# A linear-attention block on one core: the sum of keys taken earlier, the context copied by ScalarE, three query tiles turned ahead of the output weights

## The chip, the cores and the metric

One core of one Trainium2 chip. The time is the device time of one execution of the whole program in microseconds. A TensorE clock of 1.00 in the profile is 2.4 GHz, 0.50 is 1.2 GHz.

## The reference

The program is a model of two layers over 2048 tokens of 128 values. Layer 0 is a state-space mixer and a mixture of eight experts; layer 1 is an attention with positive features instead of a softmax over tokens, and again eight experts. The change touches the attention of layer 1 alone. There are 16 heads of 64 values, and 32 features a head, so 512 features a token.

```python
q, k, v = proj(Wq), proj(Wk), proj(Wv)          # [b, 16, n, 64]
qp = softmax_kernel(q, P, is_query=True)        # ratio * (exp(dd - diag - mx) + EPS), 32 features
kp = softmax_kernel(k, P, is_query=False)
k_cumsum = kp.sum(axis=-2)
D_inv = 1.0 / jnp.einsum('bhnm,bhm->bhn', qp, k_cumsum)
ctx = jnp.einsum('bhnm,bhne->bhme', kp, v)
out = jnp.einsum('bhme,bhnm,bhn->bhne', ctx, qp, D_inv)
return out.transpose(0, 2, 1, 3).reshape(b, n, H * DH) @ Wo + bo
```

The attention's result is scaled by ga and added to x, and a layer norm with shift and scale gives h, the input of the experts. All 2048 tokens share one sum of keys and one context.

## The kernel before, in words

x lies in SBUF as 128 channels by 2048 tokens, in 4 chunks of 512 tokens or 16 tiles of 128. The features of the queries (fq) and keys (fk), 16 tiles of 128 tokens by 512, and the input turned to tokens by channels (hx), are already in SBUF when `attention` (from line 1702) begins. Its instructions are written per engine in one block; each engine does its own in the written order, and counters (`wait_ge`, `then_inc`) tie them together.

The first half makes what all tokens share:

- DVE finds the maximum of the keys over all tokens (L1782 to L1788), ACT makes a weight a token from it, kw (L1949).
- ACT scales the 16 tiles of hx by kw (L1952), and then adds the small constant to the query features in four pieces (L1956, fq).
- DVE adds up the 16 tiles of fk, weighted, into two halves kacc (L1796, L1800). PE adds these over partitions with a matrix of ones (L1880) into bank 2, and ACT copies that to ksum (L1962).
- PE forms hx times fk over all 16 tiles into bank 1 (L1876): the product of input and key features. Each float32 product of 512 columns is two records of PE. ACT copies it with its constants to gt (L1959).
- PE multiplies it by the value weights, 8 pairs of heads, into bank 3 (L1884, ctx). DVE copies the diagonal blocks in four pieces of 64 partitions by 128 elements to ctxt (L1809), whose rest POOL set to zero (L1777). PE multiplies ctxt by the output weights into bank 4 (L1891), and ACT copies this to cwo (L1965). Then ACT adds a bias to all of x (L1966).

PE's written order is L1876, L1880, L1884, L1891; ACT's is fq, gt, ksum, cwo, bias; DVE's is kacc, the ctxt copies, the queries.

The second half goes over the query tiles in steps s, one tile a step, each engine with its own loop:

- DVE, two tiles at a time: `weigh` multiplies fq by ksum (L1819), `total` sums over each head (L1825), `invert` takes reciprocals (L1831); then, a tile at a time, `scaled` multiplies fq by them (L1837) into qs, a ring of four tiles. The first weigh, total and invert stand ahead of the loop; `weigh` waits for ksum (`ks_ready`).
- PE: `turn(t)` transposes tile t in four pieces (L1900) into one of three PSUM banks, `project(t)` multiplies the turned tile by cwo (L1912) into bank 3 or 4. In step s stand turn(s) and project(s - 1).
- ACT: `turned(t)` copies the turned tile to qt, a ring of four (L1972).
- Every fourth tile completes a chunk: DVE adds it to x (`add_x`, L1845, first in step 5), and mean, centring, square, variance, root, norm and modulation follow for it one step apart on PE, DVE and ACT (L219 to L256). PE turns h to rows and forms router logits (L284, L291), ACT copies both (L300, L305), and SP stores the rows.

SP loads the weights of the second experts at the beginning of the block. The experts' stage (from L544, L590) starts when all engines have left the block.

Of the kernel before, what the change touches and what calls it, by code (L numbers as in the profile page):

```python
# [12 lines left out]
ACT = mybir.ActivationFunctionType  # L13
# [3 lines left out]
P = 128  # L17
# [4 lines left out]
NT = T // P  # L22
# [9 lines left out]
NH, DH, M = 16, 64, 32  # L32
NP = NH // 2
# [4 lines left out]
RATIO = M ** -0.5  # L38


def build(nc, a, out):
    top = ExitStack()
    with top:
        def sb(name, shape, dt=F32, on=top, **kw):
            return on.enter_context(nc.sbuf_tensor(name, shape, dt, **kw))
# [17 lines left out]
        def bank(b, n=1):  # L63
            return PS[:, b * CH:(b + n) * CH]
# [10 lines left out]
        x = sb("x", [P, T])  # L75
# [5 lines left out]
        ones = sb("ones", [P, P])  # L81
# [1332 lines left out]
        wo = sb("wo", [P, NP, P], on=rw, side="right")  # L1414
# [287 lines left out]
        def attention(used_up):  # L1702
# [4 lines left out]
            with ctx:  # L1707
                G = FE // P
                RG, RS, RQ, RT = 4, 4, 3, 4
                km = sb("km", [P, 4], on=ctx)  # L1710
                kw = sb("kw", [P, NT], on=ctx)
# [69 lines left out]
                def _(dve):  # L1781
# [11 lines left out]
                    for t in range(NT):  # L1793
                        i = t % 2
# [3 lines left out]
                        else:  # L1798
                            dve.wait_ge(kacc_step, t - 1)
                            dve.scalar_tensor_tensor(kacc[:, i, :], fk[:, t, :], kw[:, t:t + 1], kacc[:, i, :],  # L1800
                                                     ALU.mult, ALU.add).then_inc(kacc_step, 1)
                    dve.wait_ge(ctxt_zero, 1)
                    dve.wait_ge(ctx_psum, 1)
                    for i in range(2):
                        half_p = slice(i * DH, (i + 1) * DH)
                        src = bank(CTX_BANK)[half_p].rearrange("p (a b m) -> p a b m", b=2, m=2 * M)
                        for b in range(2):
                            o = b * 2 * M + i * M
                            dve.tensor_copy(ctxt[half_p].rearrange("p (a b) f -> p a b f", b=2)[:, :, b, o:o + M],  # L1809
                                            src[:, :, b, i * M:(i + 1) * M]).then_inc(ctxt_ready, 1)  # L1810

                    def weigh(k):
# [55 lines left out]
                def _(pe):  # L1868
# [5 lines left out]
                    for t in range(NT):  # L1874
                        pe.wait_ge(hxw_ready, t + 1)
                        mm = pe.matmul(bank(GT_BANK), hx[:, t, :], fk[:, t, :], start=(t == 0), stop=(t == NT - 1))  # L1876
                    mm.then_inc(gt_psum, 1)
                    pe.wait_ge(kacc_step, NT)
                    for i in range(2):
                        mm = pe.matmul(bank(KS_BANK), ones[:], kacc[:, i, :], start=(i == 0), stop=(i == 1))  # L1880
                    mm.then_inc(ks_psum, 1)
                    pe.wait_ge(gt_ready, 1)
# [4 lines left out]
                    mm.then_inc(ctx_psum, 1)  # L1887
                    pe.wait_ge(ctxt_ready, 4)
                    for p in range(NP):
                        g = p // 2  # L1890
                        mm = pe.matmul(bank(CWO_BANK)[:, g * P:(g + 1) * P], ctxt[:, p, :], wo[:, p, :],  # L1891
                                       start=(p % 2 == 0), stop=(p % 2 == 1), skip_group_check=True)
                    mm.then_inc(cwo_psum, 1)

                    def turn(t):
                        pe.wait_ge(qs_ready, t + 1)
                        if t >= RQ:
                            pe.wait_ge(qt_ready, t - RQ + 1)
                        for g in range(G):
                            mm = pe.transpose(bank(Q_BANK + t % RQ)[:, g * P:(g + 1) * P],  # L1900
                                              qs[:, t % RS, g * P:(g + 1) * P], ident[:])
                        mm.then_inc(qt_psum, 1)

                    def project(t):
# [13 lines left out]
                    for s in range(LAST):  # L1918
                        if s < NT:
                            turn(s)  # L1920
# [26 lines left out]
                def _(act):  # L1947
# [6 lines left out]
                    for c in range(NC):  # L1954
                        q = fq[:, c * TPC:(c + 1) * TPC, :].rearrange("p a f -> p (a f)")
                        act.activation(q, q, ACT.Identity, bias=eps_q[:, 0:1]).then_inc(fq_ready, 1)  # L1956
                    act.wait_ge(gt_psum, 1)
                    act.wait_ge(hsum_ready, 1)
                    act.activation(gt[:], bank(GT_BANK), ACT.Identity, bias=hsum[:, 2:3],  # L1959
                                   scale=RATIO).then_inc(gt_ready, 1)  # L1960
                    act.wait_ge(ks_psum, 1)
                    act.activation(ksum[:], bank(KS_BANK), ACT.Identity, bias=eps_q[:, 1:2],  # L1962
                                   scale=RATIO).then_inc(ks_ready, 1)
                    act.wait_ge(cwo_psum, 1)
                    act.activation(cwo[:].rearrange("p g d -> p (g d)"), bank(CWO_BANK), ACT.Copy).then_inc(cwo_ready, 1)  # L1965
                    act.activation(x[:], x[:], ACT.Identity, bias=ga_bo[:]).then_inc(x1_biased, 1)  # L1966

                    def turned(t):
                        act.wait_ge(qt_psum, t + 1)
                        if t >= RT and t % TPC == 0:  # L1970
                            act.wait_ge(o1_ready, t // TPC)
                        act.activation(qt[:, t % RT], bank(Q_BANK + t % RQ).rearrange("p (g t) -> p g t", g=G),  # L1972
                                       ACT.Copy).then_inc(qt_ready, 1)

                    for s in range(LAST):
                        if s < NT:
                            turned(s)
# [107 lines left out]
```

## Time and profile before

| | us |
|---|---|
| Median of 3 runs | 770.11 |
| Lowest and highest of them | 766.36, 773.18 |
| The profiled execution's own time | 772.1 |
| Its span | 770.0 |
| Attention block in it | 548.6 to 625.8 |
| TensorE, mean granted clock | 0.895 |

The span is the time from the first to the last instruction of the profiled execution; its own time is 2.1 us more. Engines are PE (TensorE's products), PEld (its weight loads), DVE (VectorE), ACT (ScalarE), POOL (GpSimd) and SP. All moments are microseconds from the span's start.

### The profile page before, as it was taken

What the parts mean: (1) busy time and instruction counts of PE and PEld (TensorE: products, weight loads), DVE (VectorE), ACT (ScalarE), POOL (GpSimd) and SP (SyncE); (2) the same over time, 40 slices, a digit from 0 to 9 for tenths busy, and PEclk for the clock granted to TensorE, in tenths of its full rate; (3) what the DMA queues carried; (4) which work ended last, traced back from release to release, by engine and by line L of the source; (5) the groups of instructions that cost most, each with busy time, mean ns of one, the idle gap of its engine ahead of it and who ended that gap; (6) DMA issues with size and microseconds to landing.
All of it is one profiled execution on the core that took longest, in us unless ns stands there. A gap on an engine that the chain in (4) does not pass through costs nothing. (4 is left out here: it accounts for less than half of the span.)

```text
span 770.0 us, 8289 instructions
## 1 busy us (share of the span) xinstructions
PE 560.8 (73%) x2334; PEld 355.8 (46%) x2334; DVE 507.4 (66%) x739; ACT 361.9 (47%) x661; POOL 423.5 (55%) x341
## 2 busy tenths in 40 slices
PE   6682577776777684189999779999488834777775
PEld 3230122222222233166677657768247723666665
DVE  2586999999999993734444427989849656333331
ACT  3787544455554633134444226678542532434430
POOL 1053699998998981147777404467100002677770
PEclk9797699999999998579999969999698975999997
DMA  4000645423335313911111220000400010111115
GB/s 126 0 11 3 137 103 113 111 96 110 109 103 117 99 52 110 336 35 49 52 50 52 79 62 1 0 1 1 158 6 1 15 41 21 42 52 50 55 48 169
DMA packets 43977, 53.44 MB, mean 69 GB/s; under 512 B 6304, under 2 KB 28896, under 8 KB 43552
## 3 DMA queue, kind: packets, MB, share of 16 engines
q1 hardware_dynamic: 38944, 42.70, 19.9%
q0 software_dynamic: 4992, 10.23, 4.3%
q8 instruction: 21, 0.34, 0.2%
q14 instruction: 20, 0.16, 0.1%
HBM read 44.39 MB, written 8.52 MB: 69 GB/s over the span
## 5 line engine op out<-in xcount | busy, mean ns | idle before, releaser
L1135 PE MATMUL PS<-prod,ident 128*128 128x512 f32 x256 | 132.7, 648 | 39.7 <-POOL prod L1300 34.8
L1300 POOL TENSOR_TENSOR prod<-st,cs 128x1024 f32<-128x1024 f32 x64 | 149.3, 2359 | 14.2 <-DVE st L1346 14.0
L1346 DVE TENSOR_TENSOR_SCAN st<-PS,st,db 128x1024 f32<-128x1024 f32 x64 | 147.9, 2338 | 0.0
L1248 ACT ACTIVATE PS<-delta,a_neg 128x512 f32<-128x512 f32 (+1 forms) x128 | 83.1, 681 | 85.1 <-DVE st L1346 85.0
L558 POOL DMA_INDIRECT xb_f<-h_rows_f,src_f x78 | 75.7, 971 | 57.7 <-DVE src_f L658 34.5
L460 PE MATMUL PS<-expert_w,xt_f 128*128 x312 | 103.3, 456 | 0.1
L566 POOL DMA_INDIRECT y_rows_f<-ob_f,dest_f x78 | 77.1, 989 | 44.2 <-DVE ob_f L686 25.6
L1135 PEld LDWEIGHTS PS<-prod,ident 128*128 128x128 f32 x256 | 48.7, 202 | 108.7 <-POOL prod L1300 62.0
L681 DVE TENSOR_TENSOR hid_f<-sg_f,PS 128x352 f32<-128x352 f32 (+1 forms) x78 | 36.8, 471 | 68.8 <-PE PS L460 52.4
L519 ACT ACTIVATE sg_f<-PS 128x352 f32<-128x352 f32 (+1 forms) x78 | 33.0, 423 | 97.6 <-PE PS L460 97.6
L1632 POOL TENSOR_TENSOR half<-sq 128x512 f32<-128x512 f32 x32 | 41.3, 1295 | 55.5 <-ACT sq L1583 54.4
L460 PEld LDWEIGHTS PS<-expert_w,xt_f 128*128 128x128 f32 x312 | 55.7, 199 | 15.2 <-issue 1.8
L477 PE MATMUL PS<-expert_w,hidt_f 128*128 x390 | 57.0, 277 | 1.6 <-DVE ob_f L686 1.6
L1327 DVE TENSOR_TENSOR db<-u,PS 128x1024 f32<-128x1024 f32 x44 | 52.9, 1202 | 5.2 <-PE PS L1127 5.2
L453 PE MATMUL PS<-ident,xb_f 128*128 128x128 f32 x78 | 25.2, 324 | 39.6 <-DMA xb_f<-h_rows_f,src_f 31.7
L544 POOL MEMSET cum_f<- 128x1 f32 x2 | 0.2, 98 | 93.0 <-POOLq L1707 76.3
L477 PEld LDWEIGHTS PS<-expert_w,hidt_f 128*128 128x128 f32 x390 | 50.1, 193 | 2.3 <-issue 2.3
L526 ACT ACTIVATE hidt_f<-PS 128x384 f32<-128x384 f32 (+1 forms) x78 | 34.1, 437 | 30.0 <-PE PS L468 30.0
L1288 POOL TENSOR_TENSOR db<-u,bb 128x1024 f32<-128x1024 f32 x20 | 47.2, 2360 | 0.0
L674 DVE COPY xt_f<-PS 128x128 f32<-128x128 f32 x78 | 22.5, 288 | 37.1 <-PE PS L453 36.8
L1583 ACT ACTIVATE sq<-PS 128x1024 f32<-128x1024 f32 x32 | 32.8, 1024 | 25.1 <-PE PS L72 24.9
L686 DVE COPY ob_f<-PS 128x128 f32<-128x128 f32 x78 | 22.8, 292 | 27.3 <-PE PS L477 27.3
(286 smaller groups left out, 1045.5 us busy)
## 6 DMA issues: line engine op xcount, KB each, us to landing
cs<-bc_rows SPq DMA_DIRECT2D x64, 256.0 KB, 3.5
bb<-bc_rows SPq DMA_DIRECT2D x20, 256.0 KB, 4.4
expert_w<-in_w SPq DMA_DIRECT2D x2, 1408.0 KB, 8.0
expert_w<-in_w SPq DMA_DIRECT2D x4, 512.0 KB, 9.0
yb<-y_rows_f SPq DMA_DIRECT2D x8, 256.0 KB, 3.2
expert_w<-in_w SPq DMA_DIRECT2D x2, 1024.0 KB, 5.9
yb_f<-y_rows_f SPq DMA_DIRECT2D x8, 256.0 KB, 5.0
xb_f<-h_rows_f,src_f POOLq DMA_INDIRECT x78, 2.5
```

Source lines behind the costliest of these rows:

```text
L460: pe.matmul(bank(GU_BANK + b % RH * 2 + j)[:, 0:width], xt[:, b % RT, :], w[:, ds(expert[b], width)], start=True, stop=True).then_inc(done, 1)
L477: mm = pe.matmul(bank(OUT_BANK)[:, 0:P], hidt[:, b % RH, k * P:(k + 1) * P], w2[:, ds(expert[b] + k * P, P)], start=(k == 0), stop=(k == K ...
L558: pool.indirect_dma_start(xb[:, b % RX, :], None, h_rows, bass.IndirectOffsetOnAxis(ap=src[:, b:b + 1], axis=0)).then_inc(gathered[b % RX] ...
L566: pool.indirect_dma_start(y_rows, bass.IndirectOffsetOnAxis(ap=dest[:, b:b + 1], axis=0), ob[:, b, :], None).then_inc(scattered, 16)
L681: dve.tensor_tensor(hid[:, b % RH, 0:width], sg[:, b % RH, :], bank(GU_BANK + b % RH * 2 + 1)[:, 0:width], ALU.mult).then_inc(hid_ready, 1)
L1135: mm = pe.matmul(bank(Y_BANK + j), ident[:], prod[:, n % RP, j, :], start=(n == 0), stop=(n == NS - 1))
L1248: act.activation(bank(DA_BANK + (n % RA) * HV + j)[:, j:], delta[:, j, c * CH + j:(c + 1) * CH], ACT.Exp, scale=a_neg[:, j, n:n + 1]).then ...
L1288: pool.tensor_tensor(db[:, n % RB], u[:, :, c * CH:(c + 1) * CH], bb[:, g % RBB, :].unsqueeze(1).broadcast_to([P, HV, CH]), ALU.mult).then ...
L1300: pool.tensor_tensor(prod[:, n % RP], st[:, n], cs[:, n % RC, :].unsqueeze(1).broadcast_to([P, HV, CH]), ALU.mult).then_inc(prod_ready, 1)
L1327: dve.tensor_tensor(db[:, n % RB], u[:, :, c * CH:(c + 1) * CH], bank(B_BANK).unsqueeze(1).broadcast_to([P, HV, CH]), ALU.mult).then_inc(d ...
L1346: dve.tensor_tensor_scan(st[:, n].rearrange("p j t -> p (j t)"), bank(DA_BANK + (n % RA) * HV, HV), db[:, n % RB].rearrange("p j t -> p (j ...
L1632: pool.tensor_tensor(half[:, s], sq[:, s, :, 0:DH // 2], sq[:, s, :, DH // 2:DH], ALU.add).then_inc(half_ready[s], 1)
```

## The change

In the first half, PE makes the sum of keys (L1880) behind the context product's tile 9 instead of behind tile 15, and waits there for all 16 steps of kacc. ACT adds the bias to x right behind fq, then copies ksum, then gt. The four ctxt copies go from DVE to ACT, behind gt, so that DVE goes from kacc straight to the queries. On PE the turns of tiles 0, 1 and 2 stand between the ctx products and the cwo products; on ACT their copies stand between the ctxt copies and cwo's. The loops leave those three tiles out, and are otherwise as they were.

```diff
@@ -1707,6 +1707,9 @@
             with ctx:
                 G = FE // P
                 RG, RS, RQ, RT = 4, 4, 3, 4
+
+
+                KEYS_AT, AHEAD = 9, 3
                 km = sb("km", [P, 4], on=ctx)
                 kw = sb("kw", [P, NT], on=ctx)
                 hsum = sb("hsum", [P, 3], on=ctx)
@@ -1799,16 +1802,6 @@
                             dve.wait_ge(kacc_step, t - 1)
                             dve.scalar_tensor_tensor(kacc[:, i, :], fk[:, t, :], kw[:, t:t + 1], kacc[:, i, :],
                                                      ALU.mult, ALU.add).then_inc(kacc_step, 1)
-                    dve.wait_ge(ctxt_zero, 1)
-                    dve.wait_ge(ctx_psum, 1)
-                    for i in range(2):
-                        half_p = slice(i * DH, (i + 1) * DH)
-                        src = bank(CTX_BANK)[half_p].rearrange("p (a b m) -> p a b m", b=2, m=2 * M)
-                        for b in range(2):
-                            o = b * 2 * M + i * M
-                            dve.tensor_copy(ctxt[half_p].rearrange("p (a b) f -> p a b f", b=2)[:, :, b, o:o + M],
-                                            src[:, :, b, i * M:(i + 1) * M]).then_inc(ctxt_ready, 1)
-
                     def weigh(k):
 
                         if k == 0:
@@ -1873,24 +1866,19 @@
                               start=True, stop=True).then_inc(km_b, 1)
                     for t in range(NT):
                         pe.wait_ge(hxw_ready, t + 1)
-                        mm = pe.matmul(bank(GT_BANK), hx[:, t, :], fk[:, t, :], start=(t == 0), stop=(t == NT - 1))
-                    mm.then_inc(gt_psum, 1)
-                    pe.wait_ge(kacc_step, NT)
-                    for i in range(2):
-                        mm = pe.matmul(bank(KS_BANK), ones[:], kacc[:, i, :], start=(i == 0), stop=(i == 1))
-                    mm.then_inc(ks_psum, 1)
+                        gt_mm = pe.matmul(bank(GT_BANK), hx[:, t, :], fk[:, t, :], start=(t == 0), stop=(t == NT - 1))
+                        if t == KEYS_AT:
+                            pe.wait_ge(kacc_step, NT)
+                            for i in range(2):
+                                mm = pe.matmul(bank(KS_BANK), ones[:], kacc[:, i, :], start=(i == 0), stop=(i == 1))
+                            mm.then_inc(ks_psum, 1)
+                    gt_mm.then_inc(gt_psum, 1)
                     pe.wait_ge(gt_ready, 1)
                     for p in range(NP):
                         mm = pe.matmul(bank(CTX_BANK)[:, p * 2 * M:(p + 1) * 2 * M], wv[:, p * P:(p + 1) * P],
                                        gt[:, p * 2 * M:(p + 1) * 2 * M], start=True, stop=True,
                                        skip_group_check=True)
                     mm.then_inc(ctx_psum, 1)
-                    pe.wait_ge(ctxt_ready, 4)
-                    for p in range(NP):
-                        g = p // 2
-                        mm = pe.matmul(bank(CWO_BANK)[:, g * P:(g + 1) * P], ctxt[:, p, :], wo[:, p, :],
-                                       start=(p % 2 == 0), stop=(p % 2 == 1), skip_group_check=True)
-                    mm.then_inc(cwo_psum, 1)
 
                     def turn(t):
                         pe.wait_ge(qs_ready, t + 1)
@@ -1900,6 +1888,15 @@
                             mm = pe.transpose(bank(Q_BANK + t % RQ)[:, g * P:(g + 1) * P],
                                               qs[:, t % RS, g * P:(g + 1) * P], ident[:])
                         mm.then_inc(qt_psum, 1)
+
+                    for t in range(AHEAD):
+                        turn(t)
+                    pe.wait_ge(ctxt_ready, 4)
+                    for p in range(NP):
+                        g = p // 2
+                        mm = pe.matmul(bank(CWO_BANK)[:, g * P:(g + 1) * P], ctxt[:, p, :], wo[:, p, :],
+                                       start=(p % 2 == 0), stop=(p % 2 == 1), skip_group_check=True)
+                    mm.then_inc(cwo_psum, 1)
 
                     def project(t):
                         c, i = divmod(t, TPC)
@@ -1916,7 +1913,7 @@
                             mm.then_inc(o1_ready, 1)
 
                     for s in range(LAST):
-                        if s < NT:
+                        if AHEAD <= s < NT:
                             turn(s)
                         if 1 <= s <= NT:
                             project(s - 1)
@@ -1954,17 +1951,14 @@
                     for c in range(NC):
                         q = fq[:, c * TPC:(c + 1) * TPC, :].rearrange("p a f -> p (a f)")
                         act.activation(q, q, ACT.Identity, bias=eps_q[:, 0:1]).then_inc(fq_ready, 1)
+                    act.activation(x[:], x[:], ACT.Identity, bias=ga_bo[:]).then_inc(x1_biased, 1)
+                    act.wait_ge(ks_psum, 1)
+                    act.activation(ksum[:], bank(KS_BANK), ACT.Identity, bias=eps_q[:, 1:2],
+                                   scale=RATIO).then_inc(ks_ready, 1)
                     act.wait_ge(gt_psum, 1)
                     act.wait_ge(hsum_ready, 1)
                     act.activation(gt[:], bank(GT_BANK), ACT.Identity, bias=hsum[:, 2:3],
                                    scale=RATIO).then_inc(gt_ready, 1)
-                    act.wait_ge(ks_psum, 1)
-                    act.activation(ksum[:], bank(KS_BANK), ACT.Identity, bias=eps_q[:, 1:2],
-                                   scale=RATIO).then_inc(ks_ready, 1)
-                    act.wait_ge(cwo_psum, 1)
-                    act.activation(cwo[:].rearrange("p g d -> p (g d)"), bank(CWO_BANK), ACT.Copy).then_inc(cwo_ready, 1)
-                    act.activation(x[:], x[:], ACT.Identity, bias=ga_bo[:]).then_inc(x1_biased, 1)
-
                     def turned(t):
                         act.wait_ge(qt_psum, t + 1)
                         if t >= RT and t % TPC == 0:
@@ -1972,8 +1966,22 @@
                         act.activation(qt[:, t % RT], bank(Q_BANK + t % RQ).rearrange("p (g t) -> p g t", g=G),
                                        ACT.Copy).then_inc(qt_ready, 1)
 
+                    act.wait_ge(ctxt_zero, 1)
+                    act.wait_ge(ctx_psum, 1)
+                    for i in range(2):
+                        half_p = slice(i * DH, (i + 1) * DH)
+                        src = bank(CTX_BANK)[half_p].rearrange("p (a b m) -> p a b m", b=2, m=2 * M)
+                        for b in range(2):
+                            o = b * 2 * M + i * M
+                            act.activation(ctxt[half_p].rearrange("p (a b) f -> p a b f", b=2)[:, :, b, o:o + M],
+                                           src[:, :, b, i * M:(i + 1) * M], ACT.Copy).then_inc(ctxt_ready, 1)
+                    for t in range(AHEAD):
+                        turned(t)
+                    act.wait_ge(cwo_psum, 1)
+                    act.activation(cwo[:].rearrange("p g d -> p (g d)"), bank(CWO_BANK), ACT.Copy).then_inc(cwo_ready, 1)
+
                     for s in range(LAST):
-                        if s < NT:
+                        if AHEAD <= s < NT:
                             turned(s)
                         if chunk_at(s, SQUARE) is not None:
                             norm.square(act, chunk_at(s, SQUARE))
```

## Rows read from the trace of the kernel before

**Rows 1.** The page, part 1: busy time, share of the span, instructions.

```profile
PE 560.8 (73%) x2334; PEld 355.8 (46%) x2334; DVE 507.4 (66%) x739; ACT 361.9 (47%) x661; POOL 423.5 (55%) x341
```

**Rows 2.** Timeline of PE: start, duration, line, count; idle before and its releaser.

```profile
552.11 16.61 PE L1876 MATMUL PS<-fk,hx 128*128 128x512 f32 x32 [1.38 <-ACT hx L1952]
568.55 1.88 PE L1880 MATMUL PS<-kacc,ones 128*128 128x512 f32 x4
570.27 1.90 PE L1884 MATMUL PS<-gt,wv 128*128 128x64 f32 x16
573.34 2.05 PE L1891 MATMUL PS<-wo,ctxt 128*128 128x128 f32 x16 [1.18 <-DVE ctxt L1809]
577.91 1.11 PE L1900 MATMUL PS<-ident,qs 128*128 128x128 f32 x4 [2.52 <-DVE qs L1837]
...
583.11 1.81 PE L1912 MATMUL PS<-qt,cwo 128*128 128x128 f32 x8
...
585.19 1.06 PE L1912 MATMUL PS<-qt,cwo 128*128 128x128 f32 x8
586.09 0.60 PE L1900 MATMUL PS<-ident,qs 128*128 128x128 f32 x4
586.52 1.06 PE L1912 MATMUL PS<-qt,cwo 128*128 128x128 f32 x8
```

**Rows 3.** Timeline of DVE, same columns.

```profile
552.45 9.36 DVE L1800 SCALAR_TENSOR_TENSOR kacc<-fk,kw,kacc 128x512 f32<-128x512 f32 x14
572.27 1.01 DVE L1809 COPY ctxt<-PS 64x128 f32<-64x128 f32 x4 [10.46 <-PE PS L1884]
573.31 1.23 DVE L1819 TENSOR_TENSOR qk<-fq,ksum 128x1024 f32<-128x1024 f32 x1
...
577.17 0.68 DVE L1837 TENSOR_TENSOR qs<-fq,den 128x512 f32<-128x512 f32 x1
...
580.84 0.68 DVE L1837 TENSOR_TENSOR qs<-fq,den 128x512 f32<-128x512 f32 x1
...
586.83 0.34 DVE L1831 RECIPROCAL den<-den 128x32 f32<-128x32 f32 x1
587.62 0.75 DVE L1845 SCALAR_TENSOR_TENSOR x<-PS,mod,x 128x512 f32<-128x512 f32 x1 [0.45 <-PE PS L1912]
```

**Rows 4.** Timeline of ACT, same columns.

```profile
551.65 4.79 ACT L1952 ACTIVATE hx<-hx,kw 128x128 f32<-128x128 f32 x16
556.34 7.67 ACT L1956 ACTIVATE fq<-fq,eps_q 128x2048 f32<-128x2048 f32 x4
568.75 0.69 ACT L1959 ACTIVATE gt<-PS,hsum 128x512 f32<-128x512 f32 x1 [4.74 <-PE PS L1876]
570.47 0.69 ACT L1962 ACTIVATE ksum<-PS,eps_q 128x512 f32<-128x512 f32 x1 [1.03 <-PE PS L1880]
575.42 0.60 ACT L1965 ACTIVATE cwo<-PS 128x512 f32<-128x512 f32 x1 [4.27 <-PE PS L1891]
575.92 1.99 ACT L1966 ACTIVATE x<-x,ga_bo 128x2048 f32<-128x2048 f32 x1
...
614.14 0.19 ACT L305 ACTIVATE lg<-PS 128x32 f32<-128x32 f32 x1
```

**Rows 5.** Busy us by stage: PE, PEld, DVE, ACT, POOL, clock, DMA, GB/s.

```profile
573.30:587.60 14.30, 11.13 (x70) 10.54 (x71) 13.79 (x18) 4.87 (x6) 0.00 (x0) 0.76 0.00 1
...
588.28:608.70 20.42, 16.18 (x111) 13.04 (x112) 19.31 (x28) 7.74 (x14) 0.00 (x0) 1.00 0.00 0
608.70:625.85 17.15, 13.58 (x90) 10.29 (x88) 4.02 (x6) 11.23 (x22) 0.01 (x1) 0.99 0.17 47
```

**Rows 6.** The same columns around the fall of the granted clock.

```profile
557.20:577.80 20.60, 17.01 (x63) 9.32 (x61) 10.01 (x17) 10.56 (x8) 0.00 (x0) 1.00 0.08 20
577.80:584.40 6.60, 5.88 (x27) 5.48 (x28) 6.60 (x10) 1.90 (x4) 0.00 (x0) 0.50 0.01 2
```

**Rows 7.** Timeline of DVE at the start of the experts' stage.

```profile
625.89 0.29 DVE L590 TENSOR_TENSOR lg<-lg,rb 128x128 f32<-128x128 f32 x1 [3.91 <-PEq L1707]
```

## The prediction

> **What bounds the kernel now.** I read the page first, then the busy time of each engine by stage, then the timelines of PE, DVE and ACT through the attention block, from the weighing of the keys to the last store. The page says only that no engine bounds the whole: PE is busy 73% and DVE 66% of the span [rows 1]. So what counts is which wait ends last in the stretch that the change touches, 548.6 to 625.8 us.
>
> That stretch has three parts. Until 561.8 DVE sums the keys (kacc), until 564.0 ACT scales hx and adds the constant to the queries, and until 568.72 PE forms the context's product: 32 passes, two for each of 16 tiles [rows 2 to 4]. Then everything hangs on a relay: PE's product, ACT's gt (568.75), PE's ctx products (570.27), DVE's four copies (572.27), PE's cwo products (573.34), ACT's cwo copy (575.42). Only behind the four copies may DVE weigh queries, at 573.31, although the sum of keys had been in SBUF since 570.47 + 0.69 = 571.16. DVE stood idle 10.46 us before the copies; that is the wait to watch [rows 3]. From 573.3 to 587.6 DVE is the bound: 13.79 of 14.30 us busy, and it stays so until 608.7, 19.31 of 20.42 us; only then is it PE, 13.58 of 17.15 us against DVE's 4.02 [rows 5]. TensorE's granted clock was 1.00 (2.4 GHz) until 577.8, and 0.50 (1.2 GHz) for the 6.6 us from there [rows 6], then full again (four turns take 1.11 us at 577.91 and 0.60 at 586.09 [rows 2]); PE had been idle for 2.5 us before it fell. In the kernel before that costs little: the first add of a chunk (x, L1845) waits only 0.45 us for PE, behind a DVE that had been working all the time [rows 3].
>
> **The sum of keys moves ahead of the last six tiles.** No instruction is added. Pass to pass PE takes 0.43 us at the full clock, from the key products' (1.88 - 0.59)/3 [rows 2]. The tenth tile (t = 9) ends six tiles, 12 passes, before the product's end: 568.72 - 12 x 0.43 = 563.56. DVE's last key step ends at 552.45 + 9.36 = 561.81 [rows 3], 1.75 us before, so PE's new wait costs nothing. Its cover is thin only if PE gets its full clock sooner than at 557.2; a microsecond of wait there would delay the relay by as much. Behind the waiting key products stand six tiles of the context's product, and ACT's gt. The four key passes end at 563.56 + 4 x 0.43 = 565.28, and the context's product ends 4 x 0.43 later than now, at 570.44. Before, the four passes ran while ACT made gt; now they don't. PE's ctx products, at 570.27, start behind gt: 570.44 + 0.03 + 0.69 + 0.06 = 571.2, so this branch loses 0.95 us. They end 1.90 later, at 573.1 [rows 2].
>
> **ACT: bias of x first, then the sum of keys.** ACT is free of fq at 556.34 + 7.67 = 564.01. The bias of x (1.99) now stands ahead of ksum and ends at 566.0; ksum follows, 0.69, to 566.65 [rows 4]. It would be ready 0.65 us sooner without the bias, but we will see that DVE has slack. The bias itself had been hidden (it ended at 577.91, when PE began the first turn [rows 2, 4]) and x isn't read before the first add.
>
> **DVE: queries weighed at once.** The first weighing starts at 566.7 instead of 573.31, 6.6 us sooner. All steps behind it keep their distances if nobody holds them: the first scaled tile ends 4.54 after the start (571.2), the third 8.21 (574.9), the fourth's inverse and so the readiness for the first add 13.86 (580.55) [rows 3]. The ring of four scaled tiles holds the fifth, due at 577.8, until PE has turned the first: 573.7, early enough.
>
> **Context copied by ACT.** Four copies of 64 x 128 elements. The trace has no such copy on ACT. Lower bound: 128 x 32 at 0.19 each, 0.76. Upper bound: 128 x 512 at 0.60, 2.4. The nearest is 128 x 128, SBUF to SBUF: 16 in 4.79, 0.30 each, so 1.2 against the 1.01 of DVE [rows 3, 4]. From 573.15 they end at 574.35. On PE meanwhile stand the turns of tiles 0 and 1 (573.1 to 574.1, at 0.43 each and a tail) and of tile 2, which waits for DVE until 574.95 and lets the cwo products begin at 575.4 [rows 2]. So the copies have 1.0 us of slack, and even the upper bound costs 0.2. ACT's queue has the copies of the turned tiles 0 to 2 between, 0.6 each at 574.4, 574.9 and 575.6, over before cwo is.
>
> **Three tiles ahead of the output weights.** The cwo products wait in PE's queue behind the third turn: 575.4 instead of 573.34. They take 16 x 0.107 and a tail, 1.9 (2.05 now with a little waiting), to 577.3; ACT's copy 0.6, to 577.9. So cwo is later than before (576.0) by 1.9 us; that's the price. What is gained is that PE then has only projections and few turns left. Full-clock spacing: turn to projection 586.52 - 586.09 = 0.43, projection to turn 586.09 - 585.19 = 0.90 [rows 2]. From 577.96: projections 0 and 1 (1.80), turn 3 (0.43), projection 2 (0.90), turn 4 (0.43), start of projection 3 at 581.5, end 1.06 later: 582.6. The first add of x starts at 582.6 instead of 587.62: **5.0 us sooner**. DVE was ready at 580.5 and idles 2 us; so not DVE (6.6) but PE sets the gain.
>
> **What follows the first add.** At that add both kernels stand alike: turn 5 is next on PE (already 0.2 us under way), tile 5 scaled, weighing 4 next on DVE. From there every step is released by another of the block, so the 5.0 us carry through to the start of the experts at 625.9 [rows 7]. The expert weights were loaded at the block's start, and the experts don't change.
>
> **The sum.** The profiled execution took 772.1 us with a span of 770.0; 772.1 - 5.0 = 767.1. It lies 2.0 above the median of the runs shown, 770.11, so against the median I forecast **765.1**. Bounds: with ACT's copies at either end of their price -5.0 to -4.8; with PE's part at best as fast as DVE -6.6.
>
> **Rivals.** *The clock falls in the new gaps and comes back as it did before.* PE now has gaps of 0.8 us (for gt), 0.9 (for tile 2) and 0.7 (for ACT's cwo), where it had 1.2 and 2.5; for this speaks that the clock did fall in the kernel before, at 577.8, after a stretch in which PE had worked, but not without gaps [rows 2, 6]. Against it: each gap is shorter than the 2.5. If 6.6 us from 575.4 on run at 1.2 GHz, less the 0.7 in which PE waits anyway, half of 5.9 is lost: 3.0, and 2.0 remain: 768.1.
> The Trainium skill ("TensorE: Matmul & The Clock Gate", Part 4: PE-mode transpose) says that the full clock does not engage for transposes; the turns now stand between ctx and cwo, where there were products, so by that rule this rival is the likelier. The trace shows turns that run at the full clock behind projections (0.60 for four, against 1.11 at the low one), and no stretch of turns alone, so it neither confirms nor refutes it.
> *The clock stays low up to the first add: slower.* Place: PE's queue from cwo to projection 3, which is now the bound with nothing beside it. At 1.2 GHz: cwo twice 1.81, ACT 0.7, four projections at 1.81, two turns at 0.86 (half the clock of 0.43): 13.3 us from 575.4, the add at 588.7, 1.1 later than now: 771.2. It decides from some 10 us of low clock; the one low stretch seen in this block lasted 6.6.
> *The gain is swallowed later.* From 608.7 on PE is the busier one, so another chain rules the end [rows 5]. Against it: that chain too starts from the adds, and the block has no other input by then. If so: 770.1.
> *PE gets done before DVE*, as when turns and cwo overlap more than I think: then DVE's whole 6.6 count: 763.5.
>
> **Chances.** Forecast 0.75; clock falls and returns 0.10 (768.1); stays low 0.03 (771.2); swallowed 0.07 (770.1); DVE's gain 0.05 (763.5). The three runs shown lie 6.8 us apart, so I allow the forecast 4 us either side; with the rivals the range is 760.5 to 770.5. One per cent, 7.7 us, is about what a measurement of this kernel can tell from no change: faster than that 0.12 (DVE's case and the lower tail of the forecast), within it 0.85, slower 0.03.
>
> **What would show it.** In the new profile: ksum on ACT at 566.0 instead of 570.47 and the first weighing right behind it; the PE wait for kacc absent; ctx products near 571.2; four ACT copies of about 0.3; cwo near 575.4; DVE idle about 2 us before the first add at 582.6, for PE; granted clock 1.00 from 557 on. Wrong would be: a stall of PE at the key products, a clock of 0.50 between 575 and 585, or a first add at 582.6 with an end of the block that isn't 5 us sooner.

## The result, and the profile after

The changed kernel took 769.26 us (median of 20 runs, 765.72 to 772.19), the kernel before 770.91 (20 runs, 766.36 to 775.90). The ratio is 0.9956, 95% interval 0.9938 to 0.9975: 3.4 us faster, between 1.9 and 4.8. The forecast was 5.0, on the right side but too large. As a time it was 765.1, below the 770.11 of the three runs shown; 769.26 lies inside the range given, 760.5 to 770.5, and nearer to the times of two rivals (768.1 and 770.1) than to the forecast's own. What the traces show below is the forecast's mechanism and neither of theirs.

The profiled execution of the changed kernel has a time of its own of 770.89 and a span of 769.1. Its attention block begins 2.8 us later than in the trace before, because of what lies ahead of it. So moments are compared from the block's first DVE record: 548.61 in the trace before, 551.42 here. The timeline of PE after (start, duration, line, count; idle before and its releaser), against [rows 2]:

```profile
565.96 1.88 PE L1873 MATMUL PS<-kacc,ones 128*128 128x512 f32 x4
...
573.76 2.00 PE L1878 MATMUL PS<-gt,wv 128*128 128x64 f32 x16 [0.78 <-ACT gt L1960]
575.60 1.04 PE L1888 MATMUL PS<-ident,qs 128*128 128x128 f32 x8
577.58 0.66 PE L1888 MATMUL PS<-ident,qs 128*128 128x128 f32 x4 [0.93 <-DVE qs L1830]
578.07 1.95 PE L1897 MATMUL PS<-wo,ctxt 128*128 128x128 f32 x16
580.79 2.02 PE L1909 MATMUL PS<-qt,cwo 128*128 128x128 f32 x16 [0.78 <-ACT cwo L1981]
582.65 0.60 PE L1888 MATMUL PS<-ident,qs 128*128 128x128 f32 x4
583.09 1.06 PE L1909 MATMUL PS<-qt,cwo 128*128 128x128 f32 x8
...
584.42 1.06 PE L1909 MATMUL PS<-qt,cwo 128*128 128x128 f32 x8
```

DVE after, against [rows 3]:

```profile
555.26 9.36 DVE L1803 SCALAR_TENSOR_TENSOR kacc<-fk,kw,kacc 128x512 f32<-128x512 f32 x14
569.32 1.23 DVE L1812 TENSOR_TENSOR qk<-fq,ksum 128x1024 f32<-128x1024 f32 x1 [4.70 <-ACT ksum L1956]
...
576.84 0.68 DVE L1830 TENSOR_TENSOR qs<-fq,den 128x512 f32<-128x512 f32 x1
...
582.83 0.34 DVE L1824 RECIPROCAL den<-den 128x32 f32<-128x32 f32 x1
585.52 0.75 DVE L1838 SCALAR_TENSOR_TENSOR x<-PS,mod,x 128x512 f32<-128x512 f32 x1 [2.34 <-PE PS L1909]
```

ACT after, against [rows 4]:

```profile
566.72 1.99 ACT L1954 ACTIVATE x<-x,ga_bo 128x2048 f32<-128x2048 f32 x1
568.61 0.67 ACT L1956 ACTIVATE ksum<-PS,eps_q 128x512 f32<-128x512 f32 x1
573.02 0.69 ACT L1960 ACTIVATE gt<-PS,hsum 128x512 f32<-128x512 f32 x1 [3.74 <-PE PS L1869]
575.86 0.90 ACT L1976 ACTIVATE ctxt<-PS 64x128 f32<-64x128 f32 x4 [2.15 <-PE PS L1878]
...
580.05 0.60 ACT L1981 ACTIVATE cwo<-PS 128x512 f32<-128x512 f32 x1 [1.19 <-PE PS L1897]
```

The key products follow tile 9 without a gap, since DVE's last key step had ended at 564.62. The first weighing stands 17.9 us after the block's start, against 24.7, and the four copies have left DVE. Then PE has its three gaps, 0.78 for gt, 0.93 for the third scaled tile, 0.78 for cwo, and DVE, ready at 583.17, waits 2.34 us for it before the first add. The third scaled tile (576.84) is the one that PE waits for at 577.58. That add stands at 34.10, against 39.01: 4.91 sooner. The granted clock held at 1.00 through all three gaps, where it had fallen to 0.50 in [rows 6]. The windows after (columns as in [rows 5]) and the last two groups of PE show where it fell instead:

```profile
559.90:620.50 60.60, 51.68 (x307) 37.18 (x305) 42.51 (x60) 32.27 (x49) 0.00 (x0) 1.00 0.07 17
620.50:621.50 1.00, 0.97 (x8) 0.88 (x7) 0.00 (x0) 0.35 (x2) 0.00 (x0) 0.81 0.90 259
621.50:624.62 3.12, 1.66 (x8) 1.26 (x7) 0.00 (x0) 0.79 (x2) 0.04 (x2) 0.50 0.00 0
```

```profile
619.61 2.60 PE L291 MATMUL PS<-wg,h 128*128 128x8 f32 x16 [1.49 <-ACT rows_sb L300]
622.07 1.09 PE L284 MATMUL PS<-ident,h 128*128 128x128 f32 x4
```

```profile
624.62 0.29 DVE L590 TENSOR_TENSOR lg<-lg,rb 128x128 f32<-128x128 f32 x1 [4.82 <-PEq L1707]
```

The low clock met the last router products and turns: 16 passes in 2.60 us and four turns in 1.09, where turns at the full clock take 0.60 (as at 582.65). The experts begin at 73.20, 4.08 sooner than the 77.28 of [rows 7] (625.89) and not 4.91 sooner; that this low clock is the reason is borne out by the other traces, below the table.

### The profile page after: what moved, and what is told of

It reads as the page before. It is cut to its first block and busy times, and to the rows that moved or that the text cites. A ratio compares the mean times of both kernels' runs of the same rounds, so it can differ in the third digit from the quotient of the medians.

```text
span 769.1 us, 8289 instructions
## 1 busy us (share of the span) xinstructions
PE 561.4 (73%) x2334; PEld 353.8 (46%) x2334; DVE 504.7 (66%) x735; ACT 363.0 (47%) x665; POOL 424.8 (55%) x341
## 5 line engine op out<-in xcount | busy, mean ns | idle before, releaser
L1135 PE MATMUL PS<-prod,ident 128*128 128x512 f32 x256 | 135.0, 656 | 38.5 <-POOL prod L1300 33.7
L1127 PE MATMUL PS<-bc_split,sel 96*128 96x512 bf16 x44 | 18.8, 426 | 30.2 <-DVE db L1327 15.5
```

What stands on the lines that cost most here:

```text
L1135: mm = pe.matmul(bank(Y_BANK + j), ident[:], prod[:, n % RP, j, :], start=(n == 0), stop=(n == NS - 1))
```

## The experiments

Two moments of each profiled execution, in microseconds from the block's first DVE record, and the time against runs of the kernel before on the same chip:

| Kernel | First add | Experts begin | Ratio to before, 95% interval |
|---|---|---|---|
| before | 39.01 | 77.28 | |
| before, again (e9) | 37.92 | 76.18 | 1.0008 (0.9979 to 1.0038) |
| changed | 34.10 | 73.20 | 0.9956 (0.9938 to 0.9975) |
| changed, again (e1) | 34.11 | 72.76 | 0.9968 (0.9933 to 1.0002) |
| e2, keys early only | 39.34 | 77.60 | 1.0020 (0.9988 to 1.0052) |
| e3, keys late | 40.76 | 79.42 | 1.0059 (1.0025 to 1.0093) |
| e7, keys late, no turn ahead | 36.00 | 74.09 | 0.9958 (0.9936 to 0.9981) |
| e4, no turn ahead | 34.69 | 72.87 | 0.9935 (0.9900 to 0.9971) |
| e5, third turn behind | 33.21 | 71.40 | 0.9933 (0.9905 to 0.9962) |
| e6, one key product | 31.97 | 70.15 | 0.9934 (0.9903 to 0.9966) |
| e11, e6 again | 32.19 | 70.37 | 0.9934 (0.9900 to 0.9969) |
| e10, e6 with a warmed head | 34.85 | 74.31 | 0.9925 (0.9894 to 0.9955) |
| e12, the same, keys at tile 9 | 32.01 | 70.21 | 0.9920 (0.9890 to 0.9949) |
| e8, before with the gap filled | 38.25 | 76.52 | 1.0014 (0.9990 to 1.0038) |

The clock, read in half-microsecond windows, falls to 0.50 ahead of the experts in every one of these traces. Where it fell at most 1.2 us before they begin (ten traces), the way from the first add to them is 38.09 to 38.27 us. Where it fell sooner the way is longer: 2.5 us before, 38.65 (e1); 2.6, 38.66 (e3); 3.5, 39.10 (changed); 4.5, 39.46 (e10).

**e1, the changed kernel once more**, no edit.

> The changed kernel once more. All moments are counted from the first DVE record of the attention block (before: first add of x at 39.0 us, experts begin at 77.3; changed: 34.1 and 73.2). Theory 1, the gain is fixed by the order of the queues: the first add stands again at 34.1 +- 0.2 and the experts begin at 72.4 to 73.3, the later value only if the granted clock falls to 0.50 in the block's last 4 us; time 4 to 5 us under the kernel before, ratio 0.9935 to 0.995. Theory 2, part of the gain is given back outside the block: the block is again 4 to 5 us shorter, but the ratio is 0.9955 to 0.998, and another stage is longer by 1 to 3 us.

The first add stands where it did in the first trace of this kernel, to a hundredth. The clock fell near the block's end again, half a microsecond later. The ratio, 0.9968, is the one of theory 2, but its interval, 0.9933 to 1.0002, holds both theories, so the time doesn't decide.

**e9, the kernel before once more**, no edit.

> The kernel before, against itself, as a measure of what the block's length and the ratio are worth. Theory 1, the block follows from the queues and the clock's rise in it: first add at 38.3 to 39.1, experts at 76.5 to 77.3 after the block's first DVE record, while the time ahead of the block and that of the experts vary by 1 to 3 us from one execution to another; ratio 0.998 to 1.002. Theory 2, the block itself varies by more than 1 us, and the differences read from single traces are worth little.

The ratio is that of a kernel against itself, but the block was 1.10 us shorter than in the trace that I had predicted from. Theory 2 is right by 0.1 us, and that matters: both moments lie below what theory 1 allowed. DVE in this trace:

```profile
567.15 1.01 DVE L1809 COPY ctxt<-PS 64x128 f32<-64x128 f32 x4 [9.78 <-PE PS L1884]
...
582.09 0.75 DVE L1845 SCALAR_TENSOR_TENSOR x<-PS,mod,x 128x512 f32<-128x512 f32 x1
```

Its copies begin 22.98 after the block's start, not 23.66, as the clock had risen sooner in the key products (between 7.0 and 7.5 us into the block, not between 8.5 and 9.0). And the first add waits for nobody, where it had waited 0.45 us in [rows 3]; it follows the first copy by 14.94 us instead of 15.35. 0.68 and 0.41 make the 1.09. So against this trace the changed kernel's add is 3.8 us sooner, not 4.9. The mean of the two blocks before is 76.73, of the two changed ones 72.98: 3.75 us, beside the 3.4 measured.

**e2, the sum of keys early and nothing else.** The copies go back to DVE, ahead of the queries, and AHEAD is 0:

```diff
-                KEYS_AT, AHEAD = 9, 3
+                KEYS_AT, AHEAD = 9, 0
...
+                    dve.wait_ge(ctxt_zero, 1)
+                    dve.wait_ge(ctx_psum, 1)
+                    for i in range(2):
...
                     def weigh(k):
...
-                    act.wait_ge(ctxt_zero, 1)
-                    act.wait_ge(ctx_psum, 1)
-                    for i in range(2):
...
```

> One part alone: the sum of keys stays behind tile 9, but the context copies go back to DVE ahead of the queries, and no tile is turned ahead. Theory 1, DVE's order is what holds the queries: the first weighing stands about 25.7 us after the block's start (24.7 before), since gt waits for four more passes; first add near 39.9, experts near 78, 0.9 us slower than before, ratio 1.001. Theory 2, each part brings a share of its own: with ksum 4 us earlier the block is at least 2 us shorter than before, ratio 0.997.

ACT's order stays as in the changed kernel: bias, ksum, gt.

```profile
575.77 1.01 DVE L1812 COPY ctxt<-PS 64x128 f32<-64x128 f32 x4 [11.20 <-PE PS L1888]
576.81 1.22 DVE L1822 TENSOR_TENSOR qk<-fq,ksum 128x1024 f32<-128x1024 f32 x1
```

ksum was ready 17.9 us after the block's start and lay there: DVE's copies began at 24.41, and the first weighing came at 25.45. The part alone gains nothing; its block is 0.3 to 1.4 us longer than the two before, as the key products now stand ahead of gt. Theory 1 holds in the block; the time agrees with it, but can't tell 1.001 from no change.

**e3, the sum of keys late and all else as changed.**

```diff
-                        if t == KEYS_AT:
-                            pe.wait_ge(kacc_step, NT)
...
                     gt_mm.then_inc(gt_psum, 1)
+                    pe.wait_ge(kacc_step, NT)
+                    for i in range(2):
+                        mm = pe.matmul(bank(KS_BANK), ones[:], kacc[:, i, :], start=(i == 0), stop=(i == 1))
+                    mm.then_inc(ks_psum, 1)
```

On ACT, ksum goes behind gt.

> The changed kernel with the sum of keys behind tile 15 again and ksum behind gt on ACT, copies still on ACT, three tiles turned ahead. Theory 1, DVE must start early enough to be ready before PE: the first weighing stands at 22.6 us after the block's start (18 in the changed), DVE is ready for the add 13.9 later and bounds it: first add near 36.6, experts near 75.5, 2.4 us faster than before, ratio 0.997. Theory 2, PE alone sets the add: gt comes 1.7 us earlier than in the changed kernel, so the first add stands at 32.5 to 33.5 and the ratio is 0.993.

Both theories missed by 4 us and more: it was slower than the kernel before, by 0.6%. PE shows why:

```profile
577.96 1.12 PE L1887 MATMUL PS<-ident,qs 128*128 128x128 f32 x4 [3.62 <-DVE qs L1830]
579.68 1.11 PE L1887 MATMUL PS<-ident,qs 128*128 128x128 f32 x4 [0.61 <-DVE qs L1830]
581.62 1.11 PE L1887 MATMUL PS<-ident,qs 128*128 128x128 f32 x4 [0.82 <-DVE qs L1830]
582.53 3.62 PE L1896 MATMUL PS<-wo,ctxt 128*128 128x128 f32 x16
586.92 2.02 PE L1908 MATMUL PS<-qt,cwo 128*128 128x128 f32 x16 [0.78 <-ACT cwo L1980]
```

Tiles 0 to 2 are turned only as DVE delivers them, and the output weights' products stand behind all three, at 582.53, though their copies had ended at 575.32. In the 3.62 us of waiting ahead of the first turn the granted clock fell, and the output weights' products took, by chance also, 3.62 us instead of 1.9. I had counted DVE's readiness for the add, not that the third query now stands ahead of cwo in PE's queue.

**e7, as e3 with AHEAD = 0** (one constant more).

> Of the change only the move of the copies (and of the bias of x) to ACT's queue: the sum of keys late as in e3, and no tile turned ahead, as in e4. Theory 1, e3 was slow because three turned tiles made the output weights wait for queries that came late: without them the output weights start right behind the copies (24.5), DVE is ready for the add at 36.4 and bounds it; first add at 36.4 to 36.9, experts near 75.1, 2.2 us under the kernel before, ratio 0.997. Theory 2, e3 was slow because keys that come late keep PE idle and its clock low whatever stands ahead: first add after 39.

```profile
571.17 1.23 DVE L1812 TENSOR_TENSOR qk<-fq,ksum 128x1024 f32<-128x1024 f32 x1 [9.01 <-ACT ksum L1959]
...
584.95 0.65 DVE L1838 SCALAR_TENSOR_TENSOR x<-PS,mod,x 128x512 f32<-128x512 f32 x1
```

Theory 1: without the turns ahead the same late keys give a block of 74.09. (Of e3's 4.76 us more to the first add, 1.6 are its output weights' products at the low clock; e7's ran at the full one, 2.05.) DVE starts at 22.22 and works without a gap to the add at 36.00, so DVE bounds it. Moving the copies off DVE (and the bias ahead of gt on ACT) is worth 2.1 to 3.2 us of block against the two traces before, and the time says 0.9958, as much as the whole change. With late queries, turning three tiles ahead costs 5.3 us of block; what it does with early ones, e4 asks.

**e4, the changed kernel with AHEAD = 0.**

> The changed kernel with no tile turned ahead of the output weights (AHEAD = 0). Theory 1, PE has the same work either way, and turning the third tile ahead makes it wait 0.9 us for DVE: with none ahead the first add stands 0.4 us sooner than in the changed kernel, at 33.7; ratio to before equal to the changed kernel's or 0.0005 lower. Theory 2, turning ahead pays by filling PE's wait for the copies: without it the add is 1.0 to 1.3 us later, near 35.3. Theory 3, PE's longer wait lets the granted clock fall as in the kernel before: a stretch at 0.50 between the context products and the add, which then stands at 36 to 38.

```profile
573.10 3.41 PE L1897 MATMUL PS<-wo,ctxt 128*128 128x128 f32 x16 [1.04 <-ACT ctxt L1976]
576.35 1.04 PE L1888 MATMUL PS<-ident,qs 128*128 128x128 f32 x8
```

```profile
570.00:572.00 2.00, 1.94 (x16) 1.86 (x16) 2.00 (x4) 0.01 (x1) 0.00 (x0) 1.00 0.00 0
572.00:574.00 2.00, 0.96 (x5) 0.90 (x5) 2.00 (x4) 0.87 (x4) 0.00 (x0) 0.64 0.00 0
574.00:576.00 2.00, 2.00 (x11) 2.00 (x11) 2.00 (x4) 0.00 (x0) 0.00 (x0) 0.50 0.00 0
576.00:578.00 2.00, 1.70 (x15) 1.46 (x14) 2.00 (x5) 1.45 (x3) 0.00 (x0) 1.00 0.00 0
```

(Columns of the windows as in [rows 5].) Theory 3 by its mechanism, not by its size. PE waited 1.04 us for the copies, the clock fell, and cwo's 16 passes took 3.41 us; the clock was back for the projections. Against 2.05 us for them at the full clock that is 1.4 lost, yet the add is only 0.59 later than in the changed kernel. Of what was won back, 0.46 is a draw: the clock had risen sooner, between 7.0 and 7.5 us into the block, and ctx products stand at 21.88 instead of 22.34. The rest is the shorter way to cwo. Without the fall and without the early rise the add would be at 34.69 - 1.36 + 0.46 = 33.8, an estimate; theory 1 had 33.7. The experts begin at 72.87, between the 72.76 and 73.20 of the changed kernel. So with early queries too no gain from the turns ahead is shown, other than that the clock held in both traces with them. By time the two can't be told apart, and e1 and e4 were timed in the same rounds.

**e5, the third turn behind the output weights.**

```diff
-                    for t in range(AHEAD):
+                    for t in range(AHEAD - 1):
                         turn(t)
                     pe.wait_ge(ctxt_ready, 4)
...
                     mm.then_inc(cwo_psum, 1)
+                    turn(AHEAD - 1)
```

ACT's copies are moved in the same way.

> The changed kernel with the third turn put behind the output weights' products on PE, and its copy behind cwo's on ACT; two tiles stay ahead. Moments from the first DVE record of the attention block. Theory 1, the third turn holds the output weights for DVE (0.93 us of wait and 0.43 of work ahead of them) and could fill the wait for ACT's cwo instead: cwo products at 25.4 instead of 26.7, first add at 32.7 instead of 34.1, experts at 71.4 to 71.8, 1.4 us under the changed kernel, ratio to before 0.992 to 0.994. Theory 2, PE needs the third turn ahead to keep its clock: granted clock 0.50 somewhere between the context products and the add, which stands at 34.5 or later.

```profile
573.64 1.04 PE L1888 MATMUL PS<-ident,qs 128*128 128x128 f32 x8
574.85 2.05 PE L1897 MATMUL PS<-wo,ctxt 128*128 128x128 f32 x16 [0.16 <-ACT ctxt L1977]
576.74 0.60 PE L1888 MATMUL PS<-ident,qs 128*128 128x128 f32 x4
577.68 2.02 PE L1910 MATMUL PS<-qt,cwo 128*128 128x128 f32 x16 [0.34 <-ACT cwo L1982]
```

Theory 1: 0.16 us of wait ahead of the output weights instead of 0.93, 0.34 instead of 0.78 behind them, the clock at 1.00. The add is 0.5 us later than I had worked out, 0.3 of it because gt came later in this trace (ctx products 22.62 into the block, against 22.34). That the block is 71.40 all the same, inside what was expected, is in part luck: from the add to the experts it takes 38.19 us here, against the 39.10 and 38.65 of the changed kernel, as the clock fell later.

**e6, one key product.** e5, the bias of x behind ksum on ACT, and:

```diff
+                    dve.wait_ge(kacc_step, NT)
+                    dve.tensor_tensor(kacc[:, 0, :], kacc[:, 0, :], kacc[:, 1, :], ALU.add).then_inc(kacc_step, 1)
...
-                            pe.wait_ge(kacc_step, NT)
-                            for i in range(2):
-                                mm = pe.matmul(bank(KS_BANK), ones[:], kacc[:, i, :], start=(i == 0), stop=(i == 1))
+                            pe.wait_ge(kacc_step, NT + 1)
+                            mm = pe.matmul(bank(KS_BANK), ones[:], kacc[:, 0, :], start=True, stop=True)
```

> As e5, and DVE adds the two halves of kacc (0.7 us), so that PE sums the keys in one product, two passes instead of four; on ACT the bias of x stands behind ksum. Theory 1, PE is what sets the add: the two passes fewer bring gt 0.86 us sooner, first weighing at 16.6, DVE ready at 30.5, first add at 31.9 to 32.1, experts at 70.3 to 70.8, ratio to before 0.990 to 0.9925. Theory 2, DVE's extra addition holds PE at the keys: an idle gap of PE ahead of them, and the add no sooner than in e5.

```profile
563.66 1.02 PE L1875 MATMUL PS<-kacc,ones 128*128 128x512 f32 x2
...
570.61 2.00 PE L1880 MATMUL PS<-gt,wv 128*128 128x64 f32 x16 [0.78 <-ACT gt L1963]
...
573.65 2.05 PE L1899 MATMUL PS<-wo,ctxt 128*128 128x128 f32 x16 [0.17 <-ACT ctxt L1979]
```

> e6 once more, for its time. Theory 1, a block 7.1 us shorter is 7.1 us off the whole: experts at 70.0 to 70.7 and a ratio of 0.9885 to 0.993. Theory 2, the experts take some of it back: the same block, ratio 0.9935 to 0.996.

Theory 1 of e6 in the block, twice (70.15 and 70.37), with no gap ahead of the keys. By time both runs gave 0.9934, some 5 us, where e6 had expected 0.990 to 0.9925 and the block says 6.5 against the mean of the two before; the intervals reach to 0.990, so neither theory of e11 is excluded. It wasn't timed against the changed kernel in the same rounds; their intervals overlap, so that it beats it is shown for the block alone.

**e10 and e12, a warmed head.** e6 with small products in PE's two waits at the block's start (two of them ahead of `km_row`, three behind `km_b`); e10 with KEYS_AT 12, e12 with 9.

```diff
+                    for k in range(2):
+                        pe.matmul(bank(7)[:, 0:P], ident[:], x[:, 0:P], start=True, stop=True)
                     pe.wait_ge(km_row, 1)
```

> As e6, with five small products (128 x 128, their result is not used) in PE's two waits at the block's head, and the sum of keys behind tile 12 instead of 9, since PE may get there sooner. Theory 1, PE's idle head costs the first key products the full clock: with PE kept at work the clock rises 1 to 3.4 us sooner in the block and the context's product ends 0.5 to 1.7 us sooner; first add at 30.3 to 31.5, experts at 68.5 to 69.7. Theory 2, the clock rises when it did, 8.7 us after the block's start, and the block is as long as in e6, 70.15, or 0.1 to 0.3 longer.

> e10 with the sum of keys back behind tile 9: e6 and the five small products at the block's head alone. Theory 1, what cost e10 its block of 74.3 us was the later key sum: the second turned tile came late for PE, and the granted clock fell ahead of the output weights. Behind tile 9 the block is as in e6: first add at 31.6 to 32.2, experts at 69.8 to 70.7, no stretch at 0.50 between the context products and the add; the clock's first rise stays at 7.3 to 8.7 us. Theory 2, the small products at the head spoil something: the block is 72 us or longer again.

```profile
565.48 1.02 PE L1879 MATMUL PS<-kacc,ones 128*128 128x512 f32 x2
...
571.86 0.66 PE L1894 MATMUL PS<-ident,qs 128*128 128x128 f32 x4
573.58 1.00 PE L1894 MATMUL PS<-ident,qs 128*128 128x128 f32 x4 [1.07 <-DVE qs L1833]
574.38 3.28 PE L1903 MATMUL PS<-wo,ctxt 128*128 128x128 f32 x16
```

The head did nothing that a trace shows: the clock rose 8.0 to 8.5 us into e10's block, as ever. Its first add was late, 34.85 against 32.0, because the keys came late: 1.07 us of waiting for the second scaled tile, and the output weights' 16 passes took 3.28 us at the low clock. Another 1.3 us of its block lie behind the add, where the clock fell 4.5 us before the experts. With the keys at tile 9 (e12) the block is 70.21, that of e6. But e10's time is as good as that of e11, e6 again, in the same rounds (medians 767.15 and 767.49), though its traced block is 3.9 us longer. So what this trace shows isn't what every execution has: one trace is one draw.

**e8, the kernel before with its gap filled.**

```diff
                     mm.then_inc(cwo_psum, 1)
+                    for k in range(2):
+                        pe.matmul(bank(KM_BANK), ones[:], hx[:, k].unsqueeze(1).broadcast_to([P, TPC, P]),
+                                  start=True, stop=True)
```

> The kernel before with two more products of 128 x 512 (four passes, 1.7 us at the full clock, their result is not used) in PE's gap of 2.5 us between the output weights' products and the first turn. Theory 1, the low clock behind that gap costs the kernel before almost nothing, since DVE bounds there: the clock stays 1.00 or not, the first add stands at 38.6 to 39.0 and the experts at 76.9 to 77.3. Theory 2, the low clock was a part of what the change removes: with the clock kept at 1.00 the first add stands at 37 or sooner.

```profile
570.38 3.10 PE L1891 MATMUL PS<-wo,ctxt 128*128 128x128 f32 x16 [1.17 <-DVE ctxt L1809]
```

The edit did not keep the clock up: it fell already during the output weights' products, 25.2 us into the block, and was back at 28.9, about as in e9. But the first add waits for nobody here, and in e9 neither. It lies 14.94 behind the first ctxt copy (23.31), as in e9 (14.94); DVE alone sets that distance. In the trace before it was 15.35. So the low clock there was worth 0.41 us at most: theory 1, and the time, 1.0014, shows no gain either.

## Why the prediction was right or wrong

- *What bounds*: right. DVE's queue held the queries behind the context's copies; e2 shows that ksum alone doesn't free them.
- *Keys behind tile 9*: right. No wait of PE, and gt later; ctx products 22.34 us into the block (forecast 22.6).
- *Bias, then ksum, on ACT*: right, ksum at 17.2 (17.4), the first weighing at 17.9 (18.1).
- *Copies on ACT*: mis-sized without effect, 0.90 us for the four against 1.2.
- *Three tiles ahead*: right in its numbers here: cwo products at 26.65 (26.8), add at 34.10 (34.0), DVE idle 2.34 (2). That the third turn costs more than it fills was not seen; e5 gained 0.9 us at the add with it behind the output weights. And the price of the three turns was worked out, but not whether they pay: e4, without any, has as short a block.
- *What follows the first add*: **mis-sized term.** The 5.0 did not carry through: from the add to the experts it takes 38.2 us with the clock held (38.27 before), 39.10 in the changed trace and 38.65 in e1, where the clock fell near the end.
- *The sum, against one trace*: **mis-sized term.** 39.0 for the first add was a late draw, 37.9 in e9. The forecast kept the trace's 0.45 us of wait and its late rise of the clock as if the kernel always had them.
- *The clock rivals*: the clock held in the changed kernel, in both its traces, but the reason given (each new gap is shorter than the old one of 2.5 us) was weak. Between the ctx products and the first add the clock fell in e9, e8, e2, e4 and e10 during a wait of PE of 1.04 to 1.17 us or within 0.9 us behind it, in e3 in one of 3.62, and in the trace before in that of 2.52. Of the eight traces in which PE waits more than 1.0 us there, seven show a fall; e7, with 1.04 and 1.07, doesn't. Of the six with no wait above 0.93 (changed, e1, e5, e6, e11, e12) none does. That is what the traces have in common; no run varied such a wait by itself. By the rule quoted in the prediction (the Trainium skill, "TensorE: Matmul & The Clock Gate", Part 4: PE-mode transpose) the turns between ctx and cwo would have let it fall. They didn't in the changed kernel; that they are what held it was not tried by itself, as e4, which takes them away, brings a wait of 1.04 us with it.
- *"The gain is swallowed later"*, 770.1, is the rival whose time came nearest, but its mechanism isn't seen: where the clock holds, the way from the add to the experts is as long with the change as without (38.1 to 38.3 us), so no other chain of work takes over there.

Of the 1.6 us between 5.0 and 3.4 these two terms give 1.25 (5.0 less the 3.75 between the mean blocks): 0.64 at the first add, where the means lie 4.36 apart, and 0.61 behind it. This rests on two traces of each kernel, and those of the kernel before differ by 1.1 themselves. The rest, 0.35, is within the measurement. Whether the experts take something back stays open: from their start to the end it takes 144.11 and 145.35 us in the two traces before, 144.48 and 145.62 in the two of the changed kernel, so one kernel's own traces differ by more than the kernels do.

By block length against the mean of the two before (76.73), the parts come out as: keys early alone 0.9 us longer (e2), copies on ACT alone 2.6 shorter (e7), both 3.9 shorter (e4), both with the three turns ahead 3.75 shorter (changed). Each of e2, e7 and e4 is one trace.

## What to carry to other kernels

When one engine does both the shared part of a computation and the first step of the rest, look at what stands ahead of the first step in its queue: with four copies of 0.25 us given to an idle engine, and their sum of keys made earlier, the queries started 6.8 us sooner on DVE, of which the next engine in line let through 4 to 5 at the first add. Neither part does that alone: early keys by themselves gained nothing (e2), and the copies by themselves brought the queries forward by 1.8 to 2.5 us (e7). A step turned ahead of another belongs there only if its input is sure to be ready; otherwise it hands its own wait on, as in e3. And a forecast of a few microseconds should not take waits and clock stretches from one trace: they are draws, and a second trace of the kernel before shows it (e9).

## What the runs showed of the hardware

The granted clock rose between 7 and 9 us into the block in all fourteen profiled executions, with small products in PE's waits at the block's head (e10 and e12, 8.0 to 8.5) or without. It fell to 0.50 behind waits of PE of 1.04 to 1.17 us in five of them, and not behind one of 1.04 in e7 or of 1.18 in the first trace before. ScalarE copied 64 x 128 float32 elements from PSUM in 0.26 to 0.28 us each, four in 0.90, no slower than VectorE's four in 1.01 [rows 3]. Four float32 turns of 128 x 128 took 0.60 us at 1.00 and 1.09 to 1.12 at 0.50.
